# Graph kernel on one core: reciprocal roots of the cosine passes as exponentials of logarithms, and landing waits of the gathers moved back by three

**Profiler page.** How to read it: one execution, slowest core, us unless ns; L and a number is a source line. 1 busy time by engine, 2 the same in 40 slices (tenths; PEclk the granted TensorE clock), 3 DMA queues, 4 the chain that set the end, 5 groups by cost and what they waited for, 6 DMA issues and landing times.

```text
span 13048.0 us, 120859 instructions
## 1 busy us (share of the span) xinstructions
PE 7136.5 (55%) x34866; PEld 5972.7 (46%) x34866; DVE 6146.9 (47%) x13837; ACT 2622.1 (20%) x5910; POOL 9420.5 (72%) x9933
## 2 busy tenths in 40 slices
PE   8430001444444677777778888875555554444444
PEld 2230000333333677777767777773333333333333
DVE  6991000333333677777778888872222222221221
ACT  0000000000000455555555555550000000000000
POOL 5777776777777677776767777767777776777777
PEclk5555555555555555555555555555555555555555
DMA  1000001111111222222322222232222223111112
GB/s 36 5 15 10 5 5 39 27 27 27 27 27 28 43 52 49 52 52 52 45 60 63 61 61 63 62 52 45 50 50 50 49 49 49 27 27 27 27 27 26
DMA packets 430145, 505.94 MB, mean 39 GB/s; under 512 B 235856, under 2 KB 245584, under 8 KB 417584
## 3 DMA queue, kind: packets, MB, share of 16 engines
q0 software_dynamic: 317504, 279.59, 14.7%
q1 hardware_dynamic: 97730, 214.09, 4.6%
q10 hardware_dynamic: 14316, 4.81, 0.2%
HBM read 397.49 MB, written 94.54 MB: 38 GB/s over the span
## 4 chain that ended last, share of the span: by engine, by line
POOL 62%; issue 22%; DMA 8%; DVE 4%; PE 3%; SPq 0%; DVEq 0%; ACT 0%; POOLq 0%
POOL Z L658 54%; POOL bins_dst L634 8%; DMA Z<-table,pd 6%; DVE pd L1067 1%; DMA Z<-table_a,pd 1%; PE ps L1458 1%; PE ps L1460 1%; PE ps L1459 1%; DVE ps L1062 0%; PE ps L1539 0%; PE ps L1573 0%; DMA Z<-table_b,pd 0%; PE ps L1505 0%; PE ps L1416 0%; DVE hot_score L1139 0%
## 5 line engine op out<-in xcount | busy, mean ns | idle before, releaser
L658 POOL DMA_INDIRECT Z<-table,pd x4986 | 4704.5, 944 | 1892.7 <-issue 1505.3
L1555 PE MATMUL ps<-Z 128*128 128x65 f32 x9972 | 2344.1, 422 | 3341.3 <-DVE Z L1188 1201.0
L1555 PEld LDWEIGHTS ps<-Z 128*128 128x128 f32 x9972 | 2187.7, 330 | 3677.6 <-DVE Z L1188 1310.3
L1113 DVE TENSOR_TENSOR Z<-ps,pd 128x768 f32<-128x768 f32 x831 | 794.8, 957 | 2857.5 <-PE ps L1555 2849.3
L634 POOL DMA_INDIRECT bins_dst<-slot_d x1612 | 1576.4, 978 | 588.6 <-issue 489.4
L658 POOL DMA_INDIRECT Z<-table_a,pd x1662 | 1568.2, 944 | 583.6 <-issue 549.4
L658 POOL DMA_INDIRECT Z<-table_b,pd x1662 | 1568.0, 943 | 550.8 <-issue 507.5
L1505 PE MATMUL ps<-pay_d,hot 128*128 x6648 | 1560.3, 425 | 274.0 <-DVE shifted L1176 248.4
L1505 PEld LDWEIGHTS ps<-pay_d,hot 128*128 128x128 f32 x6648 | 1459.4, 330 | 418.4 <-issue 418.4
L1539 PE MATMUL ps<-Z 128*128 128x65 f32 x6648 | 1517.4, 416 | 10.7 <-ACT ps L730 5.8
L1539 PEld LDWEIGHTS ps<-Z 128*128 128x128 f32 x6648 | 1482.7, 333 | 37.8 <-issue 20.7
(11 more groups left out here) (242 smaller groups left out, 8948.6 us busy)
## 6 DMA issues: line engine op xcount, KB each, us to landing
pay_d<-locals_ SPq DMA_DIRECT2D x92, 1152.0 KB, 6.9
Z<-table,pd POOLq DMA_INDIRECT x4986, 2.5
table_b<-pay_d SPq DMA_DIRECT2D x192, 256.0 KB, 2.4
Z<-table_a,pd POOLq DMA_INDIRECT x1662, 2.5
Z<-table_b,pd POOLq DMA_INDIRECT x1662, 2.5
bins_dst<-slot_d POOLq DMA_INDIRECT x1612, 2.1
table_a<-kept SPq DMA_DIRECT2D x94, 256.0 KB
slot_d<-pay_d SPq DMA_DIRECT2D x62, 91.0 KB, 1.9
```

What stands on the lines that cost most here:

```text
L658: nc.gpsimd.indirect_dma_start(rows[:, at.slot, j, 0:width], None, ps_.table, bass.IndirectOffsetOnAxis(ap=pdi[:, g * ITEMS + j, ps_.colum ...
L1113: v.tensor_tensor(hot_d[:, at.three, :, :], every, nodes, ALU.is_equal).then_inc(hot_f_made, 1)
L1555: last = mm(p_pair[:, at.three, bass.ds(offset_of(at, j), ROW)], hot_d[:, at.three, j, :], given, start=False, stop=j == ITEMS - 1)
```

**Timings so far.**

- Time, median of 3 (lowest to highest): 13055.52 us (13048.94 to 13066.95)
- The profiled execution: its own time, its span: 13050.03 us, 13048.0 us
- Granted TensorE clock: 0.503
- POOL busy: 9420.5 us, 72%
- PE busy: 7136.5 us, 55%
- DVE busy: 6146.9 us, 47%
- ACT busy: 2622.1 us, 20%
- Share of POOL in the chain that ended last: 62%; issue 22%, DMA 8%, DVE 4%, PE 3%
- First and last gather of the three passes on `table` (edge and both cosine passes): 2185.2 and 8765.3 us
- First and last gather of the plain pass on `table_a`: 8821.6 and 10917.1 us
- First and last gather of the plain pass on `table_b`: 10949.9 and 13035.9 us

**Task.**

```python
def _agnn_layer(h, src, dst, beta, n_nodes):          # layer 1 runs it twice: the two cosine passes
    norm = jnp.sqrt(jnp.sum(h * h, axis=-1, keepdims=True))
    nh = h / jnp.maximum(norm, EPS)                   # EPS = 1e-12
    cos = jnp.sum(nh[src] * nh[dst], axis=-1)
    e = beta * cos
    m = jax.ops.segment_max(e, dst, num_segments=n_nodes)
    ee = jnp.exp(e - m[dst])
    den = jax.ops.segment_sum(ee, dst, num_segments=n_nodes)
    p = ee / den[dst]
    return relu(jax.ops.segment_sum(h[src] * p[:, None], dst, num_segments=n_nodes))

h = relu(_layernorm(x)); x = x + _L0(h, edge_index, edge_weight)   # weights: root of two softmaxes
h = relu(_layernorm(x)); x = x + _L1(h, src, dst, beta)            # two cosine layers
h = relu(_layernorm(x)); x = x + _L2(h, weight, src, dst, type_16) # a matrix per relation, 16 of them
h = relu(_layernorm(x)); x = x + _L3(h, ..., src, dst, type_32)    # 32 relations, mean, self weight, bias
```

**Change tried.** Two things. In the cosine passes the reciprocal of a root of a block's column is computed by ScalarE as exp(-0.5 ln(value + bias)), where before ScalarE took the root and VectorE the reciprocal; the table set that holds both functions is asked for at the start of those passes. And the Pool's landing waits inside a group refer to gathers three earlier: before the third gather it waits for the first three of the group before, before the sixth for the last three of the group before. Consumers of the rows now wait for both semaphores.

```diff
-        OPS, ROOTS = (14, 8, 15, 13, 3), (5, 2, 2, 2, 0)
+        OPS, ROOTS = (14, 7, 14, 13, 3), (5, 3, 3, 2, 0)
...
                     for j in range(ITEMS):
                         if j == THREE - 1 and ago:
+                            pool.wait_ge(half_gathered[ago.slot], (ps_.gathers(ago) + 1) * (16 * THREE))
+                        if j == ITEMS - 1 and ago:
                             pool.wait_ge(gathered[ago.slot], (ps_.gathers(ago) + 1) * (16 * THREE))
-                        if j == ITEMS - 1:
-                            pool.wait_ge(half_gathered[at.slot], (ps_.gathers(at) + 1) * (16 * THREE))
...
+                def root_below(at, col, bias, k):
+
+                    act.wait_ge(blk_root, root_of(p, at, k))
+                    nc.scalar.activation(col, col, ACT.Ln, bias=bias[:, 0:1]).then_inc(blk_root, 1)
+                    act.wait_ge(blk_root, root_of(p, at, k + 1))
+                    nc.scalar.activation(col, col, ACT.Exp, scale=-0.5).then_inc(blk_root, 1)
+
...
-                        nc.scalar.activation(blk_c[:, 2:3], blk_c[:, 2:3], ACT.Sqrt, bias=eps[:, 0:1]).then_inc(blk_root, 1)
+                        if ps_.softmax:
+                            root_below(at, blk_c[:, 2:3], eps, k + 1)
+                        else:
+                            nc.scalar.activation(blk_c[:, 2:3], blk_c[:, 2:3], ACT.Sqrt, bias=eps[:, 0:1]).then_inc(blk_root, 1)
...
+                    nc.scalar.preload_act_table_set("natural_log_exp_and_others")
...
                 def multiply(at):
+                    dve.wait_ge(half_gathered[at.slot], (ps_.gathers(at) + 1) * (16 * THREE))
                     dve.wait_ge(gathered[at.slot], (ps_.gathers(at) + 1) * (16 * THREE))
...
-                    then(rank, k, v.tensor_scalar(blk_c[:, 3:4], blk_c[:, 3:4], NORM_EPS, None, ALU.max))
-                    then(rank, k + 1, v.reciprocal(blk_c[:, 3:4], blk_c[:, 3:4]))
-                    then(rank, k + 2, v.tensor_scalar(tabs[:, rank.spare, D:ROW], blk_c[:, 3:4], beta_sb[:, column:column + 1], None, ALU.mult))
+                    if ps_.softmax:
+                        then(rank, k, v.tensor_scalar(blk_c[:, 3:4], blk_c[:, 3:4], 1.0 / NORM_EPS, None, ALU.min))
+                    else:
+                        then(rank, k, v.tensor_scalar(blk_c[:, 3:4], blk_c[:, 3:4], NORM_EPS, None, ALU.max))
+                        k += 1
+                        then(rank, k, v.reciprocal(blk_c[:, 3:4], blk_c[:, 3:4]))
+                    then(rank, k + 1, v.tensor_scalar(tabs[:, rank.spare, D:ROW], blk_c[:, 3:4], beta_sb[:, column:column + 1], None, ALU.mult))
...
-                        dve.wait_ge(blk_root, root_of(p, rank, 2))
-                        then(rank, k, v.reciprocal(blk_c[:, 2:3], blk_c[:, 2:3]))
+                        dve.wait_ge(blk_root, root_of(p, rank, ROOTS[p]))
+                        if not ps_.softmax:
+                            then(rank, k, v.reciprocal(blk_c[:, 2:3], blk_c[:, 2:3]))
```

More of the change, by code:

```diff
@@ L25 @@
 NORM_EPS = 1e-12
+TINY = 2e-38
 RANGE = 40.0
@@ L257, in gnn_program @@
         eps = sb("eps", [P, 1])
+        tiny = sb("tiny", [P, 1])
         hot_t = sb("hot_t", [P, RING, ITEMS, P], BF16)
@@ L755, in one @@
                         squares(at, tabs[:, at.spare, 0:D], blk_c[:, 3:4], 1.0, k)
-                        nc.scalar.activation(blk_c[:, 3:4], blk_c[:, 3:4], ACT.Sqrt).then_inc(blk_root, 1)
+                        if ps_.softmax:
+                            root_below(at, blk_c[:, 3:4], tiny, k + 1)
+                        else:
+                            nc.scalar.activation(blk_c[:, 3:4], blk_c[:, 3:4], ACT.Sqrt).then_inc(blk_root, 1)
                     return one
@@ L869, in _ @@
             v.memset(eps[:, :], LN_EPS)
+            v.memset(tiny[:, :], TINY)
             link(v.memset(neg_big[:, :], -BIG))
@@ L1286, in agnn_table @@
                     whole(rank)
-                    dve.wait_ge(blk_root, root_of(1, rank, 2))
+                    dve.wait_ge(blk_root, root_of(1, rank, 3))
                     with_factor(rank, 4, 1)
-                    cleared(rank, 7)
-                    unit_row(rank, 8)
+                    cleared(rank, 6)
+                    unit_row(rank, 7)
                 def agnn_added(rank):
@@ L1329, in work @@
                           {0: [agnn_row], 1: [agnn_table]},
-                          {0: [agnn_added], 1: [normed_parts(10)]},
+                          {0: [agnn_added], 1: [normed_parts(9)]},
                           {0: [plain_added], 1: [normed_parts(7)], 3: [self_sums]},
@@ L1551, in sums_per_node @@
                     else:
+                        pe.wait_ge(half_gathered[at.slot], (ps_.gathers(at) + 1) * (16 * THREE))
                         pe.wait_ge(gathered[at.slot], (ps_.gathers(at) + 1) * (16 * THREE))
```

**Forecast.** The prediction took the Pool to bound all five passes. Gains of 270 (cosine landing waits), 10 (plain passes) and 5 (pass ends) sum to 285 us, so 13055 - 285 = 12770 us, range 12740 to 12875.

**Outcome.** Faster: a run takes 1.9% less time than it did.

The change made the kernel faster: 12810.71 us, median of 8 runs (12806.51 to 12815.38), against 13054.64 us for the kernel before (8 runs, 13048.54 to 13068.61). The ratio is 0.9811, 95% interval 0.9801 to 0.9822, that is 244 us less. The profiled execution has a span of 12806.6 us where before had 13048.0.

A forecast was written before the change was run, and what follows sets the result against it.

The forecast's parts named there:

- the Pool bounds the passes at 1.247 us a gather: All five passes: a gather takes 0.944 us and 0.302 us of issue follow, whatever the rows hold.
- the stalls come from the refill: Cosine passes: every six groups the local_row refill fills the DMA queues, a gather lands late; landing waits total 296 us.
- a wait three gathers later absorbs such a landing: Cosine passes: six gathers give 7.48 us against the 7.57 us stall, so about 0.1 us of each is left.
- the gain in the cosine passes: Pool's landing waits in the cosine passes: 270 of 296 us counted as gone.
- does not become the bound: VectorE keeps up with the faster Pool, having waited 523 us for gathered rows, nearly twice what is taken out.
- milder rival: VectorE's row waits fall elsewhere than its block work; a third of the gain goes to free-slot waits, 12860 us; no separate chance.
- the ends of the passes win 5 us: Last blocks before a table turn: the only place where removing the table loads counts, 5 us won.
- the two plain passes: Plain passes: waits shrink less, 34 us with 59 issues of 0.3 us inside them, so 10 us won.
- the table loads lie in slack: Loads (95 of 1.283 us at exponentials, as many at roots) go, but lie in VectorE's and ScalarE's slack.
- The fear that eight gathers under way would make the Pool's instruction itself wait: Strongest rival: DMA queue limits gathers under way; nothing won, some 30 us lost, 13085 us; slower overall given 0.03.

**Why the prediction was right, and where it was off.**

The main cause of the measured outcome is that the Pool no longer stops behind the refills of local_row, the row of local node numbers that the sync queue loads every six groups of gathers. With the later landing waits alone the kernel took 0.9824 of the time before; the whole change takes 0.9811, and the new roots alone 0.9992 (0.9982 to 1.0001). The Pool's waits for landings of `table` fell from 301.5 us to 15.4 us.

- The prediction said that the Pool bounds the passes at 1.247 us a gather. That was right: its busy time did not move, and after the change four of five passes are within 22 us of 1661 times that.
- It said that the stalls come from the refill, 1152 KB every six groups. That was right. With the refill cut to an eighth (16 of 128 partitions), and the old waits kept, the gaps beyond 1.247 us between gathers of the cosine passes fell from 281.9 to 68.5 us and the kernel took 0.9850 of the time before. In the kernel before, a gather issued just behind a refill landed after 7.3 us instead of 2.5. The Trainium skill, in "DMA: Bandwidth & Descriptors", section "Queues, rings and completion order", states that each DMA engine takes its queues in turn, packet by packet; that would fit such a landing, though no run here shows the order of the packets.
- It said that a wait three gathers later absorbs such a landing. That was right. 7.57 us had to pass, and six gathers give 7.48; the first cosine pass has 8.5 us of gaps left of 147.0.
- The term that was mis-sized is the gain in the cosine passes. The prediction had 270 of 296 us gone; from first to last gather the two passes became 242.5 us shorter, 138.6 in the first and 103.9 in the second. The step that failed for the second pass is that VectorE "does not become the bound", since it had waited 523 us for rows, nearly twice what was taken out. Those 523 us were a sum over two passes with different limits. The second had only 138.2 of them, against 134.9 us of gaps of the Pool, so its slack was about used up. That row was to be had from the waits of the kernel before, 6556 to 8767 us:

```profile
DVE prod L1121 <- DMA Z<-table,pd: 138.2, 97, 9.5
```

  After the change the Pool waits in that pass for slots that are not used up, 28.9 us in all: from group 153 of 277 on 0.66 us nearly every six groups, and 15.4 us in the last nine groups. Six groups take the Pool 45 us, so the consumers need some 45.6 us for them there. The prediction's milder rival, that part of the gain goes to waits for free slots, came true in this pass, in small.
- What holds the consumers there is a chain of VectorE and TensorE. Leaving out a VectorE instruction of 0.23 us in each group of that pass ended the waits of its steady part (13.4 to 0.3 us), but not those of the last nine groups. Leaving out two thirds of TensorE's products of a finished block with the relation matrices ended both and took 38.1 us off the pass and the turn to the next pass. In the last nine groups the Pool's waits come to some 5 us in every three; the turn grew from 56.3 to 70.7 us because the Pool was done earlier and the consumers were not.
- The prediction had the ends of the passes win 5 us. That was wrong in sign: the turns and the end of the kernel grew by 30.1 us, by 14.4 behind the second cosine pass and by 4.9, 4.5, 1.3 and 5.0 us elsewhere. The last gathers fetch padding, 128 times one row. The last one of the plain pass on table_a had landed 4.9 us after its start before the change and 9.4 us after the change, as more such gathers stand in line. With different rows in the padding it took 2.7 us, and the turn behind the edge pass fell from 26.2 to 18.8 us.
- Inside the other passes the change won more than the prediction had: 25.1 us in the two plain passes where it had 10, and 8.2 us in the edge pass where it had nothing. No refill takes part there; the Pool's waits for other landings shrank (for those of `table_a` from 34.2 to 6.6 us). So luck is in the sum: 23.3 us too little here cover most of the 27.5 too many in the cosine passes, and of the 41 us between the forecast gain of 285 us and the measured 244 most is the sign of the turns.
- It said that the table loads lie in slack. That was nearly right. Over the whole span 194 loads became 5, 242 us less of ScalarE, and the roots alone changed the time by nothing that can be told. With the later waits in place the second cosine pass took 2117.0 us with square roots and reciprocals and 2104.9 without, some 12 us, one trace each; the Pool's waits for slots there were 43.4 and 28.9 us. The ratios, 0.9824 and 0.9811, do not tell the two kernels apart, and whether the loads or VectorE's reciprocals made the difference stays open, as does whether the roots win as much without the later waits: the interval of the roots alone has room for 12 us.

The fear that eight gathers under way would make the Pool's instruction itself wait did not come true: it took 944 ns as before, 977 at most on `table`.

**What to carry to other kernels.**

A wait for a landing that bounds how far an issuing engine runs ahead is to be set by the slowest landing, not by the median; a bulk load that comes once a round makes the slow ones, and it can be seen in the timeline as a long gap right behind its issue. Before a stall is counted as gain, compare it with the consumers' waits in the same pass, not over the span: what they lack comes back as waits for free buffers. Work that lies in slack before a change may be worth a little after it, when that slack is spent; here some 12 us of the roots in one pair of traces point that way, and the times do not settle it.

**What the runs showed of the hardware.**

A gather whose 128 descriptors read one and the same table row is slow. With up to eight such gathers under way, in the last 27 us of the plain pass on table_a in the kernel after, the one gather whose landing the trace gives landed after 8.5 us, and TensorE's wait for the last one ended 9.4 us after its start; where the 128 descriptors read different rows these were 2.4 and 2.7 us. During this stretch the 16 DMA engines were busy 89% of the time through the gathers' queue alone and moved 19 GB/s:

```profile
DMA packets 511, 0.52 MB, mean 19 GB/s; under 512 B 256, under 2 KB 256, under 8 KB 511
## 3 DMA queue, kind: packets, MB, share of 16 engines
q0 software_dynamic: 511, 0.52, 89.2%
```

Giving the padding entries distinct rows took 0.0029 of the time before, 38 us, off the kernel, about a sixth of what the change itself had won. The intervals of the two ratios, 0.9765 to 0.9798 and 0.9801 to 0.9822, lie just apart.
